# A transformer layer on eight cores: K of the first two chunks by column blocks, and blocks 50 and 56 exchanged between two places

## The diff under test

Places 2 and 3 exchange blocks 50 and 56. The first 32 groups are K of chunks 0 and 1 in turns of four groups, so each column block of Wk serves both chunks; Wq and Wk come laid out by groups of 128 columns, and the first four groups of Wk are four loads. All transposes of chunk 1 stand behind group 3 and their copies are on ScalarE; layer norms of the first eight tiles are ahead of the branch. The branch to a place has two levels. The bias bv is loaded later, a table of ScalarE is loaded early, and the last block of the output is stored in four column pieces.

```diff
-OWN = [list(range(1, 31)), list(range(31, 46)), [0, *range(46, 56)], list(range(56, 64))]
+OWN = [list(range(1, 31)), list(range(31, 46)), [0, *range(46, 50), *range(51, 57)],
+       [50, *range(57, 64)]]
...
+PAIRS = [[0, 3], [1, 2]]
...
-        units = [("K", 0, *sets(1)), ("K", 1, 0, 0), ("V", 0, 0, 0), ("V", 1, *sets(2))]
+        units = [("V", 0, 0, 0), ("V", 1, *sets(2))]
...
+        for x in range(32):
+            self.groups.append(("K", x // 4 % 2, x // 8 * 4 + x % 4,
+                                range(16, 32) if x == 3 else range(0)))
...
+            own_store(0)
+            k_store(0, 0)
+            own_store(1)
+            k_store(1, 0)
+            for cb in range(NVC):
+                E.dma_start(out=bvb(cb), in_=bv_i[:, cb * 512:(cb + 1) * 512]).then_inc(s_bv, 16)
+            for b in range(1, NVC):
+                for c in range(2):
+                    k_store(c, b)
...
+                nw = NVC if i == P.n - 1 else 1
+                w = D // nw
+                for x in range(nw):
+                    E.wait_ge(s_e2, 2 * (NVC * i + NVC // nw * (x + 1)))
+                    E.dma_start(out=out[i * 128:(i + 1) * 128, x * w:(x + 1) * w],
+                                in_=xout(i)[:, x * w:(x + 1) * w]).then_inc(s_out[i % NXR], 16)
...
+        def g_load(E, i, m, src, s):
+
+            E.dma_start(out=mem[:, R0 + i * D: R0 + (i + m) * D].rearrange("p (g n) -> p g n", n=D),
+                        in_=src[i: i + m].rearrange("g p n -> p g n")).then_inc(s, 16)
...
-            w_load(E, R0, 0, wk, s_w[0])
-            E.wait_ge(s_x[3], 16)
-            w_load(E, R0, 1, wk, s_w[1])
+            for i in range(4):
+                g_load(E, i, 1, wk, s_wk[i])
+            for t in range(4, 8):
+                E.wait_ge(s_tr, 4 * (t - 3))
+                E.dma_start(out=xrow(t), in_=xb[t * 128:(t + 1) * 128, :]).then_inc(s_x[t - 4], 16)
+            E.wait_ge(s_wk[1], 16)
+            g_load(E, 4, 4, wk, s_w[1])
...
+                if n == 2:
+                    ln_rstd(E, 4)
                 if n == 3:
+                    for t in range(4, 8):
+                        if t < 7:
+                            ln_rstd(E, t + 1)
+                        tr_copies(E, t)
...
-            for t in range(4):
+            for t in range(8):
                 for q in range(4):
                     ln_stats(E, t, q)
                 ln_aggr(E, t)
-                if t >= 1:
+                if t % 4:
                     ln_norm(E, t - 1)
-            ln_norm(E, 3)
+                if t % 4 == 3:
+                    ln_norm(E, t)
...
+        def by_place(E, program):
             E.wait_ge(s_pl, 16)
-            return E.to_reg(E.value_load(pls[0:1, 0:1]))
+            pair = E.to_reg(E.value_load(pls[0:1, 0:1]))
+            side = E.to_reg(E.value_load(pls[0:1, 1:2]))
+            for x in range(2):
+                with E.If_eq(pair, x):
+                    for y in range(2):
+                        with E.If_eq(side, y):
+                            program(E, PLANS[PAIRS[x][y]])
```

More of the change, by code:

```diff
@@ L87, in __init__ @@
             self.grp0[kind, c] = len(self.groups)
-            late = 4 if (kind, c) == ("K", 0) else 0
             for i in range(ng):
-                lo, hi = (min(m, max(0, x - late) * m // (ng - 2 - late)) for x in (i, i + 1))
+                lo, hi = (min(m, x * m // (ng - 2)) for x in (i, i + 1))
                 self.groups.append((kind, c, i, range(first + lo, first + hi)))
@@ L161, in __init__, with kgrp, kblk @@
                 part.append((i // 4, k % 4, i % 4, 1))
+    def kgrp(self, c, i):
+        return i // 4 * 8 + c * 4 + i % 4 if c < 2 else self.grp0["K", c] + i
+    def kblk(self, c, cb):
+        return cb * 2 + c if c < 2 else c * 4 + cb
     def nown(self, c):
@@ L190, in build_nc @@
     xq = nc.dram_tensor("xq", [NOMAX * 128, D], F32, kind="ExternalInput").ap()
-    wq = nc.dram_tensor("wq", [D, D], F32, kind="ExternalInput").ap()
-    wk = nc.dram_tensor("wk", [D, D], F32, kind="ExternalInput").ap()
+    wq = nc.dram_tensor("wq_g", [DC, 128, D], F32, kind="ExternalInput").ap()
+    wk = nc.dram_tensor("wk_g", [DC, 128, D], F32, kind="ExternalInput").ap()
     wv = nc.dram_tensor("wv", [D, D], F32, kind="ExternalInput").ap()
@@ L206, in build_nc @@
     of_i = nc.dram_tensor("ones_f", [1, 128], F32, kind="ExternalInput").ap()
-    pl_i = nc.dram_tensor("place", [1, 1], I32, kind="ExternalInput").ap()
+    pl_i = nc.dram_tensor("place", [1, 2], I32, kind="ExternalInput").ap()
     em_i = nc.dram_tensor("e_mat", [S, 128 * JC], BF16, kind="ExternalInput").ap()
@@ L245, in build_nc @@
         bks = e(nc.sbuf_tensor("bks", [128, DC], F32))
-        pls = e(nc.sbuf_tensor("pls", [1, 1], I32))
+        pls = e(nc.sbuf_tensor("pls", [1, 2], I32))
         onf = e(nc.sbuf_tensor("onf", [1, 128], F32))
@@ L280, in wblk, with wgrp @@
             return mem[:, r + cb * DC * 512: r + (cb + 1) * DC * 512]
+        def wgrp(i):
+            return mem[:, R0 + i * D: R0 + (i + 1) * D]
         def xnt(b):
@@ L381, in build_nc @@
         LAG = 3
-        LATE = {4: lambda P: 0, 8: lambda P: P.grp0["V", 0] + 8}
         NRT = 18
@@ L393, in build_nc @@
             sem(n) for n in ("ident", "consts", "masks", "wrs", "bo", "u", "vf"))
+        s_wk = [sem(f"wk{i}") for i in range(4)]
         s_w = [sem(f"w{i}") for i in range(NVC)]
@@ L414, in build_nc @@
         s_tx = [sem(f"xt_dma{i}") for i in range(2)]
+        s_tbl = sem("table")
         s_mm, s_aev, s_dev, s_ones = sem("mm"), sem("act_ev"), sem("dve_ev"), sem("v_ones")
@@ L450, in sync_start @@
                 E.dma_start(out=o, in_=i).then_inc(s_cst, 16)
-            for cb in range(NVC):
-                E.dma_start(out=bvb(cb), in_=bv_i[:, cb * 512:(cb + 1) * 512]).then_inc(s_bv, 16)
             E.dma_start(out=mks[:], in_=mk_i).then_inc(s_mk, 16)
@@ L464, in own_store, with k_store @@
                     ).then_inc(s_ost[c % 2], 16)
-            def k_store(c):
+            def k_store(c, b):
                 w = P.sub[c] * 128
[L468 to L475, removed]
+                kb = P.kblk(c, b)
+                E.wait_ge(s_aev, P.na[P.kgrp(c, 4 * b + 3) + 1])
+                E.dma_start(
+                    out=kt_scr.rearrange("(k p) r -> p k r", p=128
+                                         )[:, 4 * b: 4 * b + 4, c * CH: c * CH + w],
+                    in_=kst(kb % 2).rearrange("p (k r) -> p k r", r=CH)[:, :, 0:w],
+                ).then_inc(s_kst[kb % 2], 16)
             def v_store(c):
@@ L521, in sync_program @@
                     own_store(c)
-                    k_store(c)
+                    for b in range(NVC):
+                        k_store(c, b)
                 elif kind == "V":
@@ L621, in sync_program @@
                     ac_load(G + 1)
-                E.wait_ge(s_e2, 2 * NVC * (i + 1))
-                E.dma_start(out=out[i * 128:(i + 1) * 128, :], in_=xout(i)
-                            ).then_inc(s_out[i % NXR], 16)
+                nw = NVC if i == P.n - 1 else 1
[4 more added lines that the diff above has]
+                                in_=xout(i)[:, x * w:(x + 1) * w]).then_inc(s_out[i % NXR], 16)
                 if i >= 1 and i - 1 + NXR < P.n:
@@ L628, in sync_program @@
             for i in range(NXR):
-                E.wait_ge(s_out[i], 16 * len(range(i, P.n, NXR)))
+                last = (NVC - 1) * (i == (P.n - 1) % NXR)
+                E.wait_ge(s_out[i], 16 * (len(range(i, P.n, NXR)) + last))
         def w_load(E, r, cb, src, s):
@@ L652, in x_load @@
                 E.dma_start(out=xrow(t), in_=rows).then_inc(s_x[t % 4], 16)
-            E.wait_ge(s_w[0], 16)
-            for t in range(4, 8):
-                x_load(t)
+            E.wait_ge(s_x[3], 32)
+            g_load(E, 8, 4, wk, s_w[2])
             E.wait_ge(s_w[1], 16)
-            w_load(E, R0, 2, wk, s_w[2])
-            E.wait_ge(s_x[3], 32)
-            w_load(E, R0, 3, wk, s_w[3])
+            g_load(E, 12, 4, wk, s_w[3])
             E.wait_ge(s_w[2], 16)
@@ L676, in gpsimd_program @@
                 E.wait_ge(s_mm, P.grp0["K", P.nkv - 1] + 4 * (cb + 1))
-                w_load(E, R0, cb, wq, s_w[cb])
+                g_load(E, 4 * cb, 4, wq, s_w[cb])
             for t in range(first, P.nt):
@@ L746, in tensor_program @@
                 else:
-                    if i % 4 == 0:
-                        E.wait_ge(s_w[i // 4], 16 if kind == "K" else 32)
+                    if kind == "K" and i < 4:
+                        E.wait_ge(s_wk[i], 16)
+                    elif i % 4 == 0:
+                        E.wait_ge(s_w[i // 4], 32 if kind == "Q" and i else 16)
                     for dc in range(DC):
                         mm = E.matmul(pf[n % 4][:, 0: sub * 128],
-                                      wblk(R0, i // 4)[:, dc * 512 + (i % 4) * 128:
-                                                       dc * 512 + (i % 4 + 1) * 128],
```

(66 more changed lines are left out.)

## The program it belongs to

```python
xn = _layernorm(x, axis=-1)            # x: (2, 8192, 2048)
x = x + attn(xn) + ffn(xn)

def attn(x):                           # 16 heads of 128, causal
    q = (x @ Wq + bq).reshape(b, h, t, dh)
    k = (x @ Wk + bk).reshape(b, t, h, dh).transpose(0, 2, 3, 1)
    v = (x @ Wv + bv).reshape(b, t, h, dh).transpose(0, 2, 1, 3)
    logits = jnp.einsum('bhtd,bhds->bhts', q, k) * scale
    mask = jnp.triu(jnp.full((t, t), -jnp.inf, dtype=x.dtype), k=1)
    weights = jax.nn.softmax(logits + mask, axis=-1)
    out = jnp.einsum('bhts,bhsd->bhtd', weights, v)
    return out.transpose(0, 2, 1, 3).reshape(b, t, h * dh) @ Wo + bo

def ffn(h):                            # 32 experts of rank 16, top 2
    sc = jnp.einsum('bth,sh->bts', h, Wr)
    m = one_hot(top_k(sc, 2)).sum(axis=-2)
    g = softmax(sc) * m; g = g / (g.sum(axis=-1, keepdims=True) + 1e-08)
    hU = jnp.einsum('bth,shr->btsr', h, U)
    out = jnp.einsum('bts,btsr,srh->bth', g, hU, V)
    return out * (0.9 + 0.2 * (g @ sigmoid(attr @ Wa[0]))[..., None])
```

## Where the time went without the edit

| what | us |
| --- | --- |
| median of 3 runs | 3002.59 (3001.85 to 3002.61) |
| the profiled execution | 3002.34 |
| span of its slowest core (core 7) | 3000.8 |
| spans of places 0, 1, 2, 3 (cores 0 to 3) | 2962.8, 2987.0, 2952.5, 2998.8 |
| spans of places 0, 1, 2, 3 (cores 4 to 7) | 2961.3, 2981.9, 2955.2, 3000.8 |
| TensorE busy on core 7 | 2947.2 (98%) |
| ScalarE busy on core 7 | 1112.8 (37%) |

### Its profile

The page is one execution under the profiler, slowest core; times in us unless marked ns, Lnnn a source line. Parts: engine busy times, 40 slices in busy tenths (PEclk is TensorE's granted clock), DMA queues, the critical chain, the costliest instruction groups (busy, mean ns, idle before and its releaser), DMA issues.

```text
span 3000.8 us, 51398 instructions; the slowest of 8 cores (2952.5 to 3000.8 us)
## 1 busy us (share of the span) xinstructions
PE 2947.2 (98%) x21396; PEld 1725.0 (57%) x21396; DVE 537.7 (18%) x1024; ACT 1112.8 (37%) x1116; POOL 59.9 (2%) x95
## 2 busy tenths in 40 slices
PE   4999999999999999999999999999999999999999
PEld 2444444444444444444444444468888888888844
DVE  2113213212212212212213023000000000000023
ACT  2200110010010011011011101179999999999900
POOL 1100000000000000000000000000000000000000
PEclk9999999999999999999999999999999999999999
DMA  9945433434433443433335843963223223232233
GB/s 158 162 88 113 78 70 79 84 73 69 85 78 73 76 84 72 72 84 77 72 78 128 172 80 78 255 164 125 76 72 131 72 74 129 71 101 100 78 132 112
DMA packets 297330, 297.98 MB, mean 99 GB/s; under 512 B 175827, under 2 KB 277236, under 8 KB 289780
## 3 DMA queue, kind: packets, MB, share of 16 engines
q1 hardware_dynamic: 115908, 185.22, 19.3%
q0 software_dynamic: 48048, 75.63, 17.0%
q10 hardware_dynamic: 133120, 33.56, 6.2%
HBM read 242.86 MB, written 89.39 MB: 111 GB/s over the span
## 4 chain that ended last, share of the span: by engine, by line
PE 92%; ACT 4%; issue 2%; DMA 1%; DVE 0%; ACTq 0%; POOL 0%; SPq 0%; DVEq 0%; POOLq 0%
PE ps L750 33%; PE ps L742 29%; PE ps L835 12%; PE ps L813 12%; ACT mem L1206 4%; PE ps L864 4%; PE ps L860 1%; DMA mem<-xo_scr 1%; DMA mem<-xb 1%; PE ps L795 0%; PE ps L700 0%; ACT mem L1108 0%; PE ps L721 0%; DVE bns L876 0%; ACTq L1205 0%
## 5 line engine op out<-in xcount | busy, mean ns | idle before, releaser
L750 PE MATMUL ps<-mem 128*128 128x512 bf16 x4608 | 1003.2, 380 | 8.4 <-ACT mem L1147 7.2
L742 PE MATMUL ps<-mem 128*128 128x512 bf16 x4096 | 886.7, 379 | 0.0
L1206 ACT ACTIVATE mem<-ps 128x1536 bf16<-128x1536 f32 (+2 forms) x656 | 872.5, 1497 | 12.0 <-PE ps L813 10.3
L750 PEld LDWEIGHTS ps<-mem 128*128 128x128 bf16 x4608 | 451.3, 98 | 552.7 <-issue 14.4
L742 PEld LDWEIGHTS ps<-mem 128*128 128x128 bf16 x4096 | 400.6, 98 | 482.8
L835 PE MATMUL ps<-mem 128*128 128x129 bf16 x7744 | 551.9, 220 | 0.2 <-DVE mem L1050 0.2
L813 PE MATMUL ps<-mem 128*128 128x256 bf16 (+2 forms) x3904 | 529.1, 271 | 4.6 <-ACT mem L1206 2.0
L835 PEld LDWEIGHTS ps<-mem 128*128 128x128 bf16 x7744 | 496.1, 98 | 34.1 <-issue 0.4
L1147 ACT ACTIVATE mem<-ps,bks 128x512 bf16<-128x512 f32 x256 | 176.3, 690 | 804.5 <-PE ps L750 795.4
L813 PEld LDWEIGHTS ps<-mem 128*128 128x128 bf16 x3904 | 319.2, 97 | 65.0 <-issue 9.1
L940 DVE TENSOR_TENSOR mem<-ps,mem 128x512 bf16<-128x512 f32 x256 | 177.4, 693 | 828.6 <-PE ps L742 828.6
(11 more groups left out here) (63 smaller groups left out, 229.9 us busy)
## 6 DMA issues: line engine op xcount, KB each, us to landing
v_scr<-mem SPq DMA_DIRECT2D x64, 516.0 KB, 5.2
mem<-v_scr SPq DMA_DIRECT2D x16, 2064.0 KB, 13.4
mem<-xb POOLq DMA_DIRECT2D x64, 512.0 KB, 6.2
kt_scr<-mem SPq DMA_DIRECT2D x64, 512.0 KB, 4.9
mem<-kt_scr SPq DMA_DIRECT2D x16, 2048.0 KB, 7.8
mem<-wk POOLq DMA_DIRECT2D x4, 2048.0 KB, 30.5
mem<-wv POOLq DMA_DIRECT2D x4, 2048.0 KB, 36.1
mem<-wq POOLq DMA_DIRECT2D x4, 2048.0 KB, 16.6
```

Source lines behind the costliest of these rows:

```text
L742: mm = E.matmul(pf[n % 4], xnt(b)[:, dc * CH + rs * 128: dc * CH + (rs + 1) * 128], wblk(R1, vc)[:, dc * 512:(dc + 1) * 512], start=(dc == ...
L750: mm = E.matmul(pf[n % 4][:, 0: sub * 128], wblk(R0, i // 4)[:, dc * 512 + (i % 4) * 128: dc * 512 + (i % 4 + 1) * 128], xnt(b)[:, dc * CH ...
L1206: E.activation(out=ptp(n)[:, 0:w], in_=scp(n)[:, 0:w], func=AF.Exp, bias=-C_SHIFT, scale=SCALE).then_inc(s_ex, 1)
```

## Forecast, written ahead of the run

The slowest core, with dense TensorE, was taken to set the end: core 6 near 2955.2 + 68 - 10 = 3013 us, core 7 near 2980. The forecast was 3011 us, range 2994 to 3023.

## Measured

Slower: a run takes 1.1% more time than it did.

The changed kernel takes 3036.53 us (median), the kernel before 3002.60 us; the ratio is 1.0106, with a 95% interval of 1.0086 to 1.0127: slower by about 1%. One execution, of 3304.13 us, is left out of the ratio: cores 0 to 3 ran it in the slow state, at a granted clock of 0.91. The profiled execution took 3032.9 us.

What follows compares the result with a forecast made beforehand.

Steps and rivals of the forecast that it cites:

- K and V of a chunk for one block, and the stall behind it: Core 6, new fifteenth chunk: V 13.9 us, K 18 us, about 22 us stall before the first Q chunk, 3 us lowered clock.
- Attention of the heavier place: Attention on core 6: 96 more block pairs at 113 ns each add 11 us.
- Attention of the lighter place: Attention on core 7: 96 fewer block pairs at 113 ns each save 11 us.
- The start: First chunks on all cores: less waiting for the first column block, a net gain of 8 to 12 us.
- The end: Last output block on each core: the column store saves under 2 us.

## Review

### Why the prediction was right in its direction and wrong in its size

The main cause of the loss is the exchange of blocks 50 and 56: made alone in the kernel before it gave 1.0093 of its time, and with it undone the rest of the change gave 0.9969. The third place (place 2, cores 2 and 6), which now owns block 56, needs K and V of a 57th block. Core 6 had 45.6 us of slack and got 76.1 us more, so it took over the end. The prediction said this and forecast 3011 us (3013 by its own sum for core 6), with at most 3023; measured were 3036.5. The step that failed most is the price of the attention, taken by block pairs; the gain at the start failed next.

- **K and V of a chunk for one block, and the stall behind it (forecast: 14 + 18 + 22 us, and 3 of lowered clock): near in sum, by luck, and not right in its parts.** From the first V group to the first Q group core 6 got 54.5 us longer. The 64 matmuls of V are 13.9 us of it, at 216 ns each. K was cheaper than forecast, 14.3 us in place of 18: its price had been taken from products with V of 129 columns at 71 ns, and its matmuls took 56. The wait for the first Q chunk's transposes was 13.4 us, not 22: its last transpose landed 6.9 us after ScalarE issued it. An 11.1 us wait that had not been counted made up for it: the short K groups pass in 14.3 us, their four stores landed in 18.1 us in the median, and ScalarE waited 13.2 us for a staging buffer. With the exchange alone, where the same four stores landed in 8.1 us, TensorE's wait was 3 us, so it is no fixed price. The Q chunks and the expert projection behind got 2.8 and 3.2 us longer; the granted clock was 0.74 in the 5 us after the wait for the transposes (between TensorE's two levels, 1.2 and 2.4 GHz) and 1.00 in the next 10, which by estimate is 1.3 us of it.
- **Attention of the heavier place (forecast: 11 us, 96 pairs at 113 ns): the term that was mis-sized most; measured 24.2 us.** The forecast priced the pairs, but the attention went by tiles of up to 12 pairs. The new block list ends two of the four groups of each head with a tile of 3 pairs, where one did before, and a head needs 45 tiles instead of 44. ScalarE waits behind a short tile, since the scores of the next can't start before the exponential of the tile ahead of the short one has given its buffer back: its idle time in the exponentials rose by 11.3 us, its busy time by 12.7. With the same blocks cut into groups of 3, 3, 2 and 3 that end in tiles of 12, 7, 11 and 12 pairs, a head has 44 tiles again, and the attention fell back by 20.5 us, to 951.3. There the 96 pairs did add 10.6 us to ScalarE's busy time, but only 3.7 us to the attention, as its idle time fell. Busy and idle time come to 1.35 us for each tile in all three kernels, and 16 tiles more at that price are 21.6 us.
  The Trainium skill, "ScalarE: Activation LUTs" (Step-by-step: what each stage is for), has a throughput of 0.833 ns for each element of a partition. The trace agrees for the busy part, 10.6 us for 96 times 128 columns being 0.86 ns; the wait behind a short tile is not in that figure.
- **Attention of the lighter place (forecast: 11 us less): wrong, it was 0.** Core 7's attention took 881.7 us before and after. The last tile of its first group shrank from 7 pairs to 1, the tiles of a head stayed 41, and the 10.2 us that ScalarE was less busy came back as 10.2 us of waiting. So the exchange had nothing to give to the place it was meant to relieve, even before the other place got too long.
- **The start (forecast: 8 to 12 us gained on all cores): wrong for the place that sets the end.** V began 8.5 us earlier on core 7, but only 2.5 on core 6, and on core 4 13.0 us later. The forecast took one number for all places. Place 2 takes two jumps past other programs to reach its own, as before, and ScalarE, which makes the inverse deviation that the fifth tile's layer norm needs, arrived 13.84 us after its last copy; VectorE stood 10.08 us for it. With place 2 put first in the branch V began at 160.8 us in place of 165.5.
  The Trainium skill, "Runtime: NRT & Kernel Launch" (Instruction fetch mechanics), says that a taken branch to a target not yet fetched waits for the fetch. The trace fits: ScalarE sat idle 7.5 us ahead of its program on core 1, which takes one jump, and 13.84 us on core 6, which takes two; what is fetched there no row shows.
- **The end (forecast: under 2 us from storing by columns).** The output stage of core 6 got 6.1 us shorter, that of core 7 2.0 us longer (144.5 to 146.5). The forecast left out that the new branch changes which place is last: the end goes by the jumps that a place has still to take behind its own program. From the last output matmul to the end core 6 took 11.2 us with one jump before and 5.0 with none now, core 7 6.5 with none and 8.5 with one; with place 2 put first, and the same stores, core 6 had two jumps and took 11.4. With none on either side it is 6.5 before and 5.0 after, so the forecast for the stores may well hold; no run shows them alone.

The parts add up to the miss on core 6: attention 13 us more than forecast, start 8 more, V to the expert projection 3 more and the end 6 less give 18 us, 3031 in place of 3013 us.

### What to carry to other kernels

When work is moved between cores, price all that its new owner must do to hold it, not the work alone: here 96 block pairs, forecast at 11 us and measured at 24 with the tiles they needed, dragged K and V of another block with them, 54 us with the waits, because each place makes all K and V up to its last block. Count tiles, and look at how full the last one of each group is, before taking pairs times a price: in this pipeline with two buffers a short tile gave nothing back. And read a gain at the start on the core that will come last, since cores on other branches reach their programs at other times; the order that lets a place start early lets it end late.

### What the runs showed of the hardware that was not expected

- The exponentials' total of busy and idle time hardly moved with the fill of a tile: 1.35 us for each tile on core 6 in three kernels and on core 7 in two (884.5 us over 656 tiles both times). On core 7 one short tile per head cost 0.64 us of waiting each (10.2 us for 16), as much as it saved.
- Each jump past the programs of other places cost ScalarE about 7 us, however many programs it passed: it idled 7.5 us ahead of its program on core 1 of the changed kernel (one jump, two programs), 13.2 us on core 2 before (two jumps, two programs), 13.8 us on core 2 of the changed kernel (two jumps, three programs) and 20.6 us on core 3 before (three jumps, three programs).
- A jump behind the program costs too: in the changed kernel the cores' spans ended 5.0 us after the start of the last output matmul with none left, 7.6 and 8.5 with one, 11.9 with two (cores 6, 5, 7 and 4).
- The store of K for a chunk of one block is a quarter of a full one in bytes and landed later: on core 6 in 18.1 us in the median, the full ones in 4.1; the longest took 23.3 us. With the exchange alone the short stores landed in 8.1 us, and TensorE's wait behind them was 3 us instead of 11.
